# Attention, two norms and 16 routed experts on one core: the routed up product in rounded parts, and sums kept in x1's rows

**Profile.** The page is one execution under the profiler, slowest core; times in us unless marked ns, Lnnn a source line. Parts: engine busy times, 40 slices in busy tenths (PEclk is TensorE's granted clock), DMA queues, the critical chain, the costliest instruction groups (busy, mean ns, idle before and its releaser), DMA issues.

```text
span 819.5 us, 13772 instructions
## 1 busy us (share of the span) xinstructions
PE 715.4 (87%) x4150; PEld 474.6 (58%) x4151; DVE 564.1 (69%) x1287; ACT 395.9 (48%) x848; POOL 243.5 (30%) x321
## 2 busy tenths in 40 slices
PE   4579899998999999899999999999865899999920
PEld 3567675664665566567555565644644776667710
DVE  6755679877789977685998878644715655555545
ACT  2224455555656666566766766567303222222204
POOL 6408173440180116004211010000470413333323
PEclk9758899999999999999999999999987999999975
DMA  4663415152034103200511474321520223333254
GB/s 133 166 168 96 114 41 142 33 136 67 1 73 111 52 2 85 72 1 14 143 44 53 140 249 134 87 73 54 138 102 13 67 73 103 103 103 101 79 185 155
DMA packets 45609, 75.95 MB, mean 93 GB/s; under 512 B 6207, under 2 KB 23871, under 8 KB 45375
## 3 DMA queue, kind: packets, MB, share of 16 engines
q1 hardware_dynamic: 37935, 57.55, 26.3%
q0 software_dynamic: 4896, 13.67, 4.8%
q10 hardware_dynamic: 2720, 4.00, 1.4%
HBM read 41.91 MB, written 32.93 MB: 91 GB/s over the span
## 4 chain that ended last, share of the span: by engine, by line
PE 65%; DVE 13%; issue 7%; DMA 5%; ACT 3%; POOL 2%; SPq 2%; ACTq 1%; another core or an unknown queue 1%; POOLq 0%; DVEq 0%
PE banks_ps L1087 14%; PE banks_ps L1144 14%; PE banks_ps L1124 12%; PE banks_ps L1184 7%; PE banks_ps L1220 5%; DVE mx L1355 5%; PE banks_ps L1002 2%; SPq L565 2%; PE banks_ps L1197 2%; ACT probs L885 2%; PE banks_ps L1233 2%; PE banks_ps L1284 1%; DMA q_stack<-kq_split 1%; PE banks_ps L1092 1%; PE banks_ps L1208 1%
## 5 line engine op out<-in xcount | busy, mean ns | idle before, releaser
L885 ACT ACTIVATE probs<-banks_ps 128x512 f32<-128x512 f32 (+3 forms) x640 | 302.4, 545 | 191.0 <-PE banks_ps L1124 172.8
L1355 DVE TENSOR_REDUCE mx<-banks_ps 128x1 f32<-128x512 f32 (+3 forms) x576 | 307.7, 593 | 69.0 <-PE banks_ps L1087 68.0
L1087 PE MATMUL banks_ps<-k_stack,q_stack 96*128 96x512 f32 (+3 forms) x832 | 250.4, 365 | 12.3 <-issue 7.0
L1124 PE MATMUL banks_ps<-q_stack,k_stack 98*128 98x512 f32 (+3 forms) x640 | 242.3, 397 | 12.1 <-ACT probs L885 6.5
L1087 PEld LDWEIGHTS banks_ps<-k_stack,q_stack 96*128 96x128 f32 x832 | 151.2, 201 | 89.8 <-DVE mx L1355 36.6
L1124 PEld LDWEIGHTS banks_ps<-q_stack,k_stack 98*128 98x128 f32 x640 | 122.6, 195 | 50.1 <-ACT probs L885 28.0
L737 POOL TENSOR_SCALAR_AFFINE_SELECT probs<-probs 128x512 f32<-128x512 f32 x64 | 40.8, 640 | 325.8 <-ACT probs L885 325.7
L1144 PE MATMUL banks_ps<-probs,v_ones 128*17 128x512 f32 (+3 forms) x1280 | 133.6, 534 | 1.1 <-POOL probs L737 0.9
L795 POOL DMA_INDIRECT token_y<-ys,dest x47 | 45.6, 969 | 89.0 <-DVE ys L1769 51.2
L1144 PEld LDWEIGHTS banks_ps<-probs,v_ones 128*17 128x17 f32 x1280 | 29.2, 97 | 65.5 <-issue 38.3
L1184 PE MATMUL banks_ps<-w_up_sb,xg_t 128*128 x188 | 65.8, 472 | 0.3 <-ACT xg_t L942 0.3
(11 more groups left out here) (182 smaller groups left out, 708.3 us busy)
## 6 DMA issues: line engine op xcount, KB each, us to landing
kq_split<-kq_stage SPq DMA_DIRECT2D x96, 128.0 KB, 2.4
k_stack<-kq_split SPq DMA_DIRECT2D x8, 768.0 KB, 6.2
q_stack<-kq_split SPq DMA_DIRECT2D x32, 192.0 KB, 4.9
xg<-slot_x SPq DMA_DIRECT2D x47, 130.0 KB, 2.1
slot_x<-blank SPq DMA_DIRECT2D x11, 520.0 KB, 7.8
w_up_sb<-w_up SPq DMA_DIRECT2D x16, 352.0 KB
x_raw<-xT SPq DMA_DIRECT2D x4, 512.0 KB, 6.2
yg<-token_y SPq DMA_DIRECT2D x4, 512.0 KB, 4.5
```

Source lines behind the costliest of these rows:

```text
L885: nc.scalar.activation(probs[:, s % PROB_BUFS, h, off:CH], score_bank(n)[:, off:CH], ACT.Exp)\
L1087: ins = nc.tensor.matmul(dst[:, at:at + keys], q_stack[0:STACK, u % 4, h, tile * P:(tile + 1) * P], k_stack[0:STACK, pair, kb * CH + k0:kb ...
L1124: nc.tensor.matmul(score_bank(n)[:, off:CH], k_stack[:, 2 * g + h // 2, b * P:(b + 1) * P], q_stack[:, u % 4, h, off:CH], start=True, stop ...
L1355: last = nc.vector.tensor_reduce(mx[:, u % 2, h * TPC + tile, column:column + 1], bank_of(bank)[:, at:at + keys], AX.X, ALU.max)
```

**Starting point.**

| | before |
|---|---|
| median of 3 runs | 824.91 us (822.46 to 824.99) |
| profiled execution, its own time | 821.37 us |
| its span in the trace | 819.5 us |
| busy: PE, DVE, ACT, POOL | 715.4, 564.1, 395.9, 243.5 us |
| 720 to 740 us (slot tiles): PE, DVE, ACT, POOL busy | 19.77, 11.36, 5.55, 7.70 us, granted clock 1.00 |
| 540 to 560 us (last unit of attention): PE, DVE, ACT busy | 19.70, 7.67, 13.19 us |
| first and last start of the up product of slot tiles | 658.7 and 779.2 us |
| transfer of the last chunk's input rows (`x_tok_last`) | issued at 573.0 us, 3.6 us to landing |
| GpSimd's 8 last row scatters | 640.87 to 651.7 us |
| first load of a slot tile's rows | issued at 653.3 us |
| first turning of a slot tile's rows on PE | 657.7 us |

**Computes.**

```python
# DIM = 256, INTER = 176, N_EXPERTS = 16, TOP_K = 2, SHARED_INTER = 352
def _swiglu(t, wa, wb, wo):
    h = silu(t @ wa.T) * (t @ wb.T)
    return h @ wo.T
t = x.reshape(-1, DIM)                          # the rows after the first layer norm ("x1")
scores = softmax(t @ gate_w.T, axis=-1)
weights, indices = top_k(scores, TOP_K)
y = zeros_like(t)
for e in range(N_EXPERTS):
    w_e = sum(where(indices == e, weights, 0.0), axis=-1)
    y = y + _swiglu(t, w1[e], w3[e], w2[e]) * w_e[:, None]
z = _swiglu(t, sw1, sw3, sw2)
return layernorm(x + y + z)
```

**Change tried.** The up weights of all 16 experts are split into a rounded part and a remainder in SBUF (`w_up`, twice the room), and so are the turned rows of each slot tile (`xg_t`). The up product takes six matmuls on `F32R` operands where it took two on float32. The splitting is new work: 7 experts are split by VectorE in the last unit of attention, 9 by ScalarE and VectorE between the shared items, and VectorE takes the remainder of each slot tile's rows. To make room, the sums of shared and routed results live in `x1`'s own rows (`base` is gone), `x1_t` has one tile per chunk, and tiles are laid out anew. The loads of weights are issued in another order: `dn_raw` and the last chunk's input rows after the last scores, the last four experts' up weights and most down weights within the shared part.

```diff
+    SPLIT_ORDER = (0, 1, 12, 2, 3, 4, 13, 5, 6, 7, 14, 15, 8, 9, 10, 11)
+    ALONE = 7
+    ALONE_AT = tuple(first_step[UNITS - 1] + 4 + n for n in range(ALONE))
...
-            sp.wait_ge(weights_low, 6)
+            sp.wait_ge(pe_scores, GH * NS)
+            sp.dma_start(dn_raw, t["s_dn"]).then_inc(shared_loaded, 16)
             sp.dma_start(x_tok[LAST_C], ...).then_inc(tokens_loaded, 16)
-            sp.wait_ge(pe_scores, GH * NS)
-            load_expert_down(2, 6)
-            load_expert_down(6, 10)
-            sp.wait_ge(scattered, 16 * TOP_K * TT)
+            for n in range(4):
+                sp.wait_ge(pe_gate, 2 * n + 1)
+                load_expert_up(EXPERTS - 4 + n)
+                load_expert_down(3 * n, 3 * n + 3)
+            sp.wait_ge(experts_ready, 1)
+            load_expert_down(12, EXPERTS)
+            for c in range(NCH):
+                sp.wait_ge(scattered[c], 16 * TOP_K * TPC)
...
             for n in range(SHARED):                         # ScalarE
                 shared_item(n)
+                if ALONE + n < EXPERTS:
+                    e = SPLIT_ORDER[ALONE + n]
+                    act.wait_ge(up_loaded[ALONE + n], 16)
+                    act.wait_ge(up_high, ALONE + n)
+                    nc.scalar.activation(w_up[:, e, 1], w_up_raw[:, e, 0], ACT.Copy).then_inc(up_high, 1)
...
-            def up(n, par, n0, x_of, e):
+            def up(n, par, n0, e):
...
-                pe.wait_ge(xt_copied, j + 1)
+                pe.wait_ge(xt_low, j + 1)
...
-                up(j, j0 % 2, j0, lambda k: xg_t[:, j0 % 2, k, :], bass.ds(own, 1))
+                up(j, j0 % 2, j0, bass.ds(own, 1))
...
+            def low_expert(n):                              # VectorE
+                e = SPLIT_ORDER[n]
+                if n < ALONE:
+                    dve.wait_ge(up_loaded[n], 16)
+                    nc.vector.tensor_copy(w_up[:, e, 1], w_up_raw[:, e, 0]).then_inc(up_high, 1)
+                dve.wait_ge(up_high, n + 1)
+                nc.vector.tensor_tensor(w_up[:, e, 0], w_up_raw[:, e, 0], w_up[:, e, 1].bitcast(F32), ALU.subtract).then_inc(up_low, 1)
...
             def take_shared(b):
                 dve.wait_ge(pe_shared, NG * (b + 1))
+                dve.wait_ge(scattered[b], 16 * TOP_K * TPC)
                 for two in range(2):
-                    nc.vector.tensor_tensor(base[:, ...], x[:, ..., 0:E], y_ps[two]..., ALU.add).then_inc(shared_taken, 1)
+                    rows = sum_of(b)[:, 2 * two:2 * two + 2]
+                    nc.vector.tensor_tensor(rows, rows, y_ps[two]..., ALU.add).then_inc(shared_taken, 1)
...
             for n in range(SHARED):                         # VectorE
                 wide_hide(n)
                 split_hidden(n)
+                if ALONE + n < EXPERTS:
+                    low_expert(ALONE + n)
...
+            def low_rows(j, par):
+                dve.wait_ge(xt_copied, j + 1)
+                nc.vector.tensor_tensor(xg_t[:, par, 1], xt_ps[par]..., xg_t[:, par, 0].bitcast(F32), ALU.subtract).then_inc(xt_low, 1)
...
             def slot_tile(j, r, j0):                        # VectorE
                 if j0 % 2 == 0:
                     route(j, min(2, SLOTS - j0), r, j0)
+                if j0 == 0:
+                    low_rows(0, 0)
+                if j0 + 1 < SLOTS:
+                    low_rows(j + 1, (j0 + 1) % 2)
                 hide(j, j0 % 2, j0)
```

More of the change, by code:

```diff
@@ L170, in build_program @@
     ROWS_AT = tuple(FREE_AT + 34 + 2 * c for c in range(LAST_C))
-    EXPERT_UP_AT = tuple(first_step[UNITS - 3] + 1 + 3 * e for e in range(5)) + \
-        tuple(first_step[UNITS - 2] + 1 + 2 * e for e in range(6)) + tuple(first_step[UNITS - 1] + 1 + 2 * e for e in range(5))
+    SPLIT_ORDER = (0, 1, 12, 2, 3, 4, 13, 5, 6, 7, 14, 15, 8, 9, 10, 11)
+    ALONE = 7
+    EXPERT_UP_AT = tuple(first_step[UNITS - 3] + 3 + 5 * n for n in range(3)) + \
+        tuple(first_step[UNITS - 2] + 1 + 4 * n for n in range(4)) + tuple(first_step[UNITS - 1] + 1 + 3 * n for n in range(5))
+    ALONE_AT = tuple(first_step[UNITS - 1] + 4 + n for n in range(ALONE))
     for p in range(EARLY // 2):
@@ L238, in build_program @@
         late = early + 4 * 13312
-        sb("late", [P, 35072])
-        w_raw = sb("w_raw", [P, 2048])
+        sb("late", [P, 37120])
         def words(of, at, n):
@@ L246, in lay @@
             return nc.alloc_sbuf_tensor_at(name, shape, dt, offset=region + 4 * at)[:]
+        w_raw = lay("w_raw", late, 35072, [P, 2048])
         k_stack = lay("k_stack", late, 0, [ROWS, HEADS // 2, S], F32R)
@@ L262, in build_program @@
         latent_hi = lay("latent_hi", early, 12800, [P, CH], F32R)
-        x1_t = [lay("x1t_first", early, 0, [P, 2, KT, LAST_C * CH], F32R), lay("x1t_last", late, 22032, [P, 2, KT, CH], F32R)]
-        x1 = [lay("x1_first", early, 6144, [P, EARLY, ROW]), lay("x1_last", late, 20992, [P, TPC, ROW])]
+        x1_t = [lay(f"x1t{c}", early, 2048 * c, [P, 2, KT, CH], F32R) for c in range(LAST_C)]
+        x1_t.append(lay("x1t_last", early, 0, [P, 2, KT, CH], F32R))
+        x1 = [lay("x1_first", early, 6144, [P, EARLY, ROW]), lay("x1_last", late, 22528, [P, TPC, ROW])]
         shared_up = lay("shared_up", early, 9264, [P, 2, KT, 2, SHARED_INTER], F32R)
@@ L293, in build_program @@
-        silu = lay("silu", late, 30224, [P, 2, INTER])
-        base = lay("base", late, 30720, [P, TT, E])
-        var_eps2, rstd2, neg_mean, shift = (lay(name, late, 34816 + TT * n, [P, TT])
+        xg = lay("xg", early, 2048, [P, RING, ROW])
+        xg_t = lay("xg_t", early, 3088, [P, 2, 2, KT, P], F32R)
+        silu = lay("silu", early, 4112, [P, 2, INTER])
+        hidden = lay("hidden", early, 4464, [P, 2, INTER])
+        hidden_t = lay("hidden_t", early, 4816, [HALF, 2, 2, P])
+        ys = lay("ys", early, 0, [P, RING, E])
@@ new lines, in build_program @@
+        stats2 = lay("stats2", early, 1024, [P, TT, 6])
+        mean_var2 = lay("mean_var2", early, 1120, [P, TT, 2])
+        w_up_raw = lay("w_up_raw", late, 0, [P, EXPERTS, 2, KT, 2 * INTER])
+        w_up = lay("w_up_split", late, 0, [P, EXPERTS, 2, KT, 2 * INTER], F32R)
+        w_dn = lay("w_dn_sb", late, 28928, [HALF, EXPERTS, 2, E])
+        yg = lay("yg", late, 0, [P, 2, TOP_K, TPC, E])
+        x_tok_last = lay("x_tok_last", late, 22528, [P, TPC, E])
+        dn_raw = lay("dn_raw", late, 23568, [P, NG, E])
@@ L296, in build_program @@
+        shared_dn = [lay("dn_high", late, 24576, [P, NG, E], F32R), lay("dn_low", late, 23568, [P, NG, E], F32R)]
+        wide = lay("wide", late, 25344, [P, 2, CH])
+        hidden_split = lay("hidden_split", late, 26368, [P, 2, 2, CH], F32R)
+        var_eps2, rstd2, neg_mean, shift = (lay(name, late, 24336 + TT * n, [P, TT])
                                             for n, name in enumerate(("var_eps2", "rstd2", "neg_mean", "shift")))
-        part_w = lay("part_w", late, 34880, [P, 2 * RING, TOP_K])
@@ L298, in build_program @@
-        which = lay("which", late, 34896, [P, 2 * RING, TOP_K])
-        weight = lay("weight", late, 34912, [P, 2 * RING])
-        dest = lay("dest", late, 34920, [P, 2 * RING], I32)
+        part_w = lay("part_w", late, 24400, [P, 2 * RING, TOP_K])
+        which = lay("which", late, 24416, [P, 2 * RING, TOP_K])
+        weight = lay("weight", late, 24432, [P, 2 * RING])
+        dest = lay("dest", late, 24440, [P, 2 * RING], I32)
         ident = sb("ident", [P, P])
@@ L411, in build_program @@
         tokens_loaded = sem("tokens_loaded")
+        up_loaded = [sem(f"up_loaded{n}") for n in range(EXPERTS)]
+        up_high = sem("up_high")
+        up_low = sem("up_low")
+        xt_low = sem("xt_low")
         shift_ready = sem("shift_ready")
@@ L416, in build_program @@
         experts_ready = sem("experts_ready")
-        scattered = sem("scattered")
+        scattered = [sem(f"scattered{c}") for c in range(NCH)]
         xg_loaded = [sem(f"xg_loaded{r}") for r in range(RING)]
@@ L471, in over_slots, with sum_of @@
                 body(j, j % RING, j)
+        def sum_of(b):
+            return x1[1][:, :, 0:E] if b == LAST_C else x1[0][:, b * TPC:(b + 1) * TPC, 0:E]
         def load_results(eng, k):
@@ L904, in _ @@
             copy_output(UNITS - 1)
+            act.wait_ge(shared_loaded, 16 * 5)
+            nc.scalar.activation(shared_dn[0], dn_raw, ACT.Copy).then_inc(weights_high, 1)
             def gate_of(n, par, n0):
@@ L917, in shared_item @@
                 if n >= 2:
-                    act.wait_ge(wide_hidden_done, n - 1)
-                nc.scalar.activation(wide_silu[0:rows, n % 2], gate_ps[n % 2][0:rows], ACT.Silu).then_inc(wide_silu_done, 1)
+                    act.wait_ge(hidden_low, n - 1)
+                nc.scalar.activation(wide[0:rows, n % 2], gate_ps[n % 2][0:rows], ACT.Silu).then_inc(wide_silu_done, 1)
                 act.wait_ge(wide_hidden_done, n + 1)
@@ L923, in shared_item @@
                     act.wait_ge(pe_shared, n - 1)
```

(59 more changed lines are left out.)

47 lines of the change are left out of this document (11 added, 36 removed).

**Estimate beforehand.** The prediction took TensorE's matmuls to bound the slot tiles. A gain of 10.3 us there, less 3.5 us for late input rows and splits between shared items, gave near 7 us: 818 us, range 812 to 825.

**Outcome.** Run time went up by 1.8%.

| | before | after |
|---|---|---|
| median, 10 runs each | 822.28 us | 836.46 us |
| ratio | | 1.0184, 95% interval 1.0152 to 1.0216 |
| profiled execution, its own time / span | 821.37 / 819.5 us | 834.72 / 833.0 us |
| first start of the up product of slot tiles | 658.7 us | 662.1 us |
| last start of it | 779.2 us | 792.7 us |

The kernel is slower by 1.8%. The ratio is worked out from all ten runs of each kernel, all of them in the same fast state, and not from the two medians. The traces put 10.1 of the 13.5 us into the stretch of slot tiles, which was to get 10.3 us shorter, and 3.4 us ahead of it. The 3.4 us are less sure: in four traces of kernels whose code is the same up to the slot tiles (this one and three of the experiments), the first up product starts between 661.8 and 668.4 us.

The account below looks back on a forecast made before the run.

Parts of the forecast that it names:

- 10.3 us shorter: Slot tiles: the shorter up product saves about 0.22 us a tile with gaps, 10.3 us over 47 tiles.
- TensorE bounds the slot tiles: Slot tiles, 720 to 740 us: TensorE busy 19.77 us, no wait in its chain, 2.51 us a tile.
- six matmuls take 0.97 us: Up product of slot tiles: six matmuls of 352 columns at 0.161 us each, where the old product has 1.21 us.
- VectorE gets one more pass a tile: Slot tiles: a pass of 128x256, about 0.43 us, brings VectorE to 1.85 of 2.3 us, no new bound.
- seven splits of weights in the last unit of attention: Last unit of attention: splits of 0.5 and 0.9 us each cost nothing, as VectorE is under half busy.
- the nine between the shared items: Shared items: VectorE gets 0.9 us more nine times; PE paces most items, so counted as 2 us lost.
- late last input rows: Before the shared part: rows issued near 575 us land near 581, first reader ran at 579.75, so 1.5 us lost.
- longer stalls in the shared part: Shared part: unexplained stalls beside scatters grow with weight loads; three more of 4 us give 830 us; slower had 0.10.

**Why the prediction was wrong.**

The prediction was 818 us, 812 to 825. Measured were 836.46 us beside 822.28 us before. The main cause is the sequencer of TensorE, the part that works off its queue of instructions: it loads expert numbers into registers, computes the addresses that depend on them, and hands the matmuls on. The split up product has four such addresses instead of two, and six matmuls instead of two. With two loads of an expert number a tile, the sequencer's round came to 2.73 us at the least, more than the 2.28 us that the new matmuls take and more than the 2.51 us of a tile before; the mean of a tile went from 2.60 to 2.82 us. With one of the two loads taken away in most tiles, and nothing else changed, the changed kernel went from 1.0184 to 0.9982 of the kernel before, and the slot tiles from 130.6 to 113.4 us. With a third load they rose to 163.7 us. The addresses and the matmuls became more in one step in every run; that it is the addresses is read from the sequencer's records, in which two take 0.26 us and four 0.52.

- The forecast said that TensorE bounds the slot tiles, because it is busy 19.77 of 20 us and its chain holds no wait. This is the step that failed. It took the matmuls for the bound and so counted their shortening, 0.22 us a tile, as a gain. The sequencer's queue was as long as the matmuls already: in the trace of the kernel before no gap between two of its records in the slot tiles is longer than 0.21 us, and keeping the expert number in its register there took 3.0 us out of the slot tiles. So shorter matmuls could gain nothing, and two more addresses made each tile 0.22 us longer. The rows for it were in the trace (94 number loads of 302 ns each, followed by 151 ns of register work), but no engine's busy time counts them.
- It said that six matmuls take 0.97 us where the old product took 1.21. Right: 0.97 us, and 2.28 us a tile, wherever the sequencer keeps up. The 10.3 us that this was to save in the slot tiles came out as 10.1 us lost. With the number kept in both kernels, it is 4.1 us gained (117.5 to 113.4 us): most tiles gain 0.21 us, but two in eight, at each turn of the loop, still load two numbers, and there the sequencer makes them longer.
- It said that VectorE gets one more pass a tile and is no new bound. Right for the stretch: leaving the pass out left the slot tiles at 130.6 us, and with the sequencer relieved VectorE was busy 14.45 of 20 us. The first tile, whose rows are not turned ahead, lost 1.1 us by it.
- It put the seven splits of weights in the last unit of attention at nothing and the nine between the shared items at 2 us. No run separates the seven. Of the nine, those at five steps between shared items made these 4.2 us longer in all; other steps vary too much from trace to trace to read, and the times of whole kernels do not resolve it (by them splitting cost 10.1 us beyond the layout, give or take 4, and the slot tiles account for 10.4).
- It put the late last input rows at 1.5 us. They cost nothing: they landed at 580.01 us, not near 581, and the pass of VectorE ahead of their reader ended at 580.12. But the shared down weights, loaded late with them, were split only then, 0.96 us of VectorE's time, and the first shared item's pass started 1.3 us later than before. The size was nearly right by luck, and the cause was another.
- It saw the strongest way to the other side in longer stalls in the shared part. That was the wrong place: the loss came in the slot tiles. New layout and load order together, measured with a plain up product, cost 5 us (0.61%, 0.27 to 0.95), where the forecast had 1.5 us for the order and nothing for the layout. Moving the last load of weights off the scatters brought little or nothing back (0.46% remained), so the cause of most of it is open.

In sum, by the ratios about 1.2% of the 1.84% lost come with the split product, the sequencer's loss in the slot tiles above all, and 0.6% with the new layout and load order. And the gain that was sought is small: with the expert number kept in both, the kernel before took 816.11 us and the changed one 817.98.

The Trainium skill, DMA: Bandwidth & Descriptors, section "Latency and other measured facts", puts the floor of a tensor_load at about 600 ns and says that the compiler unrolls by four to amortize it. Here the record of one is 302 ns, about half of that; with its register work and the gaps a load costs 0.64 us, or 0.72 us by the run with a third one. Which of the two the page's figure counts, no run here shows.

**What to carry to other kernels.**

Where operands are picked at run time, count the sequencer's round as an engine of its own: register loads, one address for each distinct operand, waits and branches, with the gaps between them. Splitting a product in three added to exactly that part here, while it shortened the part that the busy times show. A busy TensorE does not rule this out: the kernel before was busy 19.77 of 20 us, and its sequencer had no pause either. If TensorE's idle time is put down to "issue" while its neighbours wait for it, look at the PEldq rows, and keep a number in its register before making the matmuls faster.

**What the runs showed of the hardware.**

- A load of one number from SBUF to a register of TensorE's sequencer takes a record of 302 ns in the median, and 0.64 to 0.72 us of the queue in all. An address computation has a record of 37 to 65 ns and takes 0.12 to 0.14 us of the queue.
- These do not overlap with each other, but they do with matmuls: at 2.28 us a tile with one load, TensorE had no idle time.
- Where the sequencer was late, the matmuls behind it looked longer as well: the up product 1.15 us against 0.97, the two that turn the rows 0.41 us against 0.22. Before the change, too, the chain has 1.21 and at times 1.36 us for the up product, and 1.19 with the expert number kept.
- Operands in two rounded parts, with 352 columns, took 0.16 us a matmul at a granted clock of 1.00, on the line between 0.119 for 256 and 0.230 for 512.
